# The last stage of a four-layer kernel with its steps in another order on four engines

### Which function is being tuned?

```python
DIM = 128
DEPTH = 6
HEADS = 16
DIM_HEAD = 64
WINDOW = 32
...
def attn_layer(x, Wqkv, qs, ksc, Wo):
    ...
    q = l2norm(q) * qs
    k = l2norm(k) * ksc
    ...
    q = q * cos * scale + rotate_half(q) * sin * scale
    inv = 1.0 / scale
    k = k * cos * inv + rotate_half(k) * sin * inv
    out = local_attention(q, k, v)
    out = out.transpose(0, 2, 1, 3).reshape(b, n, INNER)
    return out @ Wo

def ffn_layer(x, g, bln, W1, b1, W2, b2):
    mu = x.mean(-1, keepdims=True)
    var = ((x - mu) ** 2).mean(-1, keepdims=True)
    xn = (x - mu) / jnp.sqrt(var + 1e-05) * g + bln
    hg = xn @ W1 + b1
    a, gate = jnp.split(hg, 2, -1)
    return a * jax.nn.gelu(gate, approximate=False) @ W2 + b2
for i in range(DEPTH):
    x = attn_layer(shift_tokens(x), Wqkv[i], q_scale[i], k_scale[i], Wo[i]) + x
    x = ffn_layer(shift_tokens(x), ln_g[i], ln_b[i], W1[i], b1[i], W2[i], b2[i]) + x
```

### Which lines change?

The four loops over the visits are written anew. A pass now takes the scores of visit i, the feed-forward part's first half of visit i-1, its second half of visit i-2, and the projections of visit i+1. Both halves of the scores are made one after the other, the keys' rotation is moved behind the sums of squares, the sums are made in two halves (keys, then queries), and the banks are given out anew. GpSimd makes the next round's rotary tables ahead of the clamp and the scaling, where it made them behind both. The second half of the turned probabilities is copied by ScalarE (`turned_back(i, 1)`), where VectorE did it (`second_probs`). The cut diff leaves out most removed lines, which stand in the functions above.

```diff
 SHIFTS = ((slice(0, HALF), 0), (slice(HALF, P), 1))
-K_AT, Q_AT, V_AT = 0, 2, 2
-TURNED_AT = 4
-SCORES_AT = 4, 6
-PROB_AT = 6, 7
-HEADS_AT = 2
-Y_BANK = 0
-MOMENTS_BANK = 1
-GATE_AT, VALUE_AT, SECOND_AT = 0, 1, 0
+Q_AT, K_AT, V_AT = 4, 2, 4
+TURNED_Q_AT, TURNED_K_AT = 2, 6
+SCORES_AT = 2, 0
+PROB_AT = 0, 1
+HEADS_AT = 0
+Y_SLOT = 0, 0
+CENTRED_SLOT = 4, 0
+SECOND_SLOT = 1, 3
+VARIANCE_SLOT = 7, 1
+VALUE_AT, GATE_AT = 6, 7
...
+    def gates(t):
         pe.wait_ge(s["hn"], t)
...
+        for k in range(3):
+            first(t, k, 1)
+    def ungated(t):
+        for k in range(3):
+            first(t, k, 0)
     def second(t):
         w = f.w[VISIT_AT[t][0] % 2]
         pe.wait_ge(s["glu"], 3 * t)
         for k, rows in enumerate(FF_ROWS):
...
+            last = T.matmul(slot(m, *SECOND_SLOT), w.w2[0:rows, k, :], f.gl[k][0:rows, :], start=k == 0, stop=k == 2)
         last.then_inc(s["second"], 1)
...
@@ -1828,87 +1828,88 @@
         if t > EACH:
             pe.wait_ge(s["added"], t - EACH)
...
+        if t > 0:
+            pe.wait_ge(s["v_copied"], t)
+        if has_ffn(t - 2):
+            pe.wait_ge(s["c_copied"], t - 2)
         project(t, Q_AT, 0).then_inc(s["qk_made"], 1)
     def keys(t):
...
+        if t > 0:
+            pe.wait_ge(s["exped"], 4 * t - 2)
+        project(t, K_AT, 1).then_inc(s["qk_made"], 1)
+    def values(t):
+        pe.wait_ge(s["qk_squared"], 2 * t + 2)
+        project(t, V_AT, 2).then_inc(s["v_made"], 1)
+    def turn_queries(t):
+        pe.wait_ge(s["products"], 2 * t + 2)
+        pe.wait_ge(s["rotated"], 2 * t + 1)
+        for k in range(QB):
+            last = T.transpose(slot(m, TURNED_Q_AT + k // 4, k % 4), f.rot[t % 2][:, k * P:(k + 1) * P], m.ident)
+        last.then_inc(s["qk_turned"], 1)
+    def turn_keys(t):
         if has_ffn(t - 2):
...
+        here, after, ffn = 0 <= i < VISITS, i + 1 < VISITS, has_ffn(i - 1)
+        if 1 <= i <= VISITS:
+            outputs(i - 1)
         if here:
...
+            turn_keys(i)
         if ffn:
...
+            pe.wait_ge(s["v_copied"], min(i + 1, VISITS))
+            centre(i - 1)
+        if has_ffn(i - 2):
+            second(i - 2)
+        if here:
+            pe.wait_ge(s["turned"], 2 * i + 2)
+            masks(i, 0)
+            scores(i, 0, range(GROUP))
+            if i >= 1:
+                pe.wait_ge(s["added_y"], i)
+            if has_ffn(i - 2):
+                pe.wait_ge(s["added"], i - 2)
+            masks(i, 2)
+            scores(i, 2, range(GROUP))
         if ffn:
...
+            variance(i - 1)
+        if after:
+            queries(i + 1)
+            keys(i + 1)
+        if ffn:
+            gates(i - 1)
         if here:
...
+            pe.wait_ge(s["exped"], 4 * i + 4)
+            probs(i, 0)
         if ffn:
...
+            ungated(i - 1)
+        if after:
+            values(i + 1)
         if here:
...
+            probs(i, 1)
+            pe.wait_ge(s["v_spread"][i % 2], 16 * v_moves(i))
+            heads(i, 0)
+            heads(i, 1)
+        if after:
+            turn_queries(i + 1)
     pe.wait_ge(s["added"], VISITS - 1)
     for c in range(1, QT):
...
         ss = f.ss[t % 2]
-        act.wait_ge(s["sumsq"], t + 1)
+        act.wait_ge(s["sumsq"], 2 * t + 2)
         A(ss, ss, ACT.Ln, scale=NORM_SHIFT, bias=f.tiny)
         act.drain()
         A(ss, ss, ACT.Exp, scale=-0.5).then_inc(s["rnorm"], 1)
+    def front_keys(t):
+        before = f.kT[1 - t % 2][:, :, P:KEYS] if follows(t) else repeat(f.xa[:, 0:WIN], QB)
+        A(f.kT[t % 2][:, :, 0:WIN], before, ACT.Copy)
     def turned_keys(t):
-        kT = f.kT[t % 2]
-        before = f.kT[1 - t % 2][:, :, P:KEYS] if follows(t) else repeat(f.xa[:, 0:WIN], QB)
-        A(kT[:, :, 0:WIN], before, ACT.Copy)
...
-    def first_probs(t):
-        act.wait_ge(s["p_made"][0], t + 1)
+    def turned_back(t, j):
+        act.wait_ge(s["p_made"][j], t + 1)
         for e in range(2):
             for u in range(2):
-                to, got = f.turned_probs(0, e, u)
+                to, got = f.turned_probs(j, e, u)
                 last = A(to, got, ACT.Copy)
-        last.then_inc(s["p_copied"][0], 1)
+        last.then_inc(s["p_copied"][j], 1)
...
     act.preload_act_table_set(EXP_LN)
...
+    for i in range(-1, VISITS + 2):
+        here, after = 0 <= i < VISITS, i + 1 < VISITS
+        if 1 <= i <= VISITS:
+            turned_back(i - 1, 1)
+        if has_ffn(i - 2):
+            gelus(i - 2)
             act.preload_act_table_set(EXP_LN)
         if here:
...
+            turned_queries(i)
+            turned_keys(i)
+        if has_ffn(i - 1):
+            deviation(i - 1)
+        if here:
+            exponentials(i, 0)
+            exponentials(i, 1)
+        if has_ffn(i - 1):
+            root(i - 1)
+        if after:
+            front_keys(i + 1)
+        if here:
+            exponentials(i, 2)
+            exponentials(i, 3)
+        if after:
+            square(i + 1, "k", K_AT)
+            square(i + 1, "q", Q_AT)
+        if here:
+            turned_back(i, 0)
+        if after:
+            norms(i + 1)
...
+    def rotate(t, j, at):
         layer, c = VISIT_AT[t]
         half = slice(j * INNER, (j + 1) * INNER)
         raw, tab = wide_heads(at), f.tab[layer % 2]
+        if t > 0:
+            dve.wait_ge(s["rotated"], 2 * t - 1 + j)
         if not follows(t):
             dve.wait_ge(s["tables"], layer + 1)
...
+        if j == 1:
+            dve.wait_ge(s["qk_squared"], 2 * t + 1)
+        dve.wait_ge(s["qk_made"], 2 * t + 1 + j)
         V.tensor_tensor(by_heads(f.rot[t % 2][:, half]), raw, tab[:, c:c + 1, 2 * j, :].broadcast_to([P, LH, DH]),
                         ALU.mult)
         to = by_heads(f.sin[:, half])
@@ -2066,9 +2077,10 @@
                                    tab[:, c:c + 1, 2 * j + 1, here].broadcast_to([P, LH, 32]), ALU.mult)
         last.then_inc(s["products"], 1)
...
+    def sums(t, j):
+        dve.wait_ge(s["qk_squared"], 2 * t + 2 - j)
+        V.tensor_reduce(f.ss[t % 2][:, j * LH:(j + 1) * LH], by_heads(f.sq[:, j * INNER:(j + 1) * INNER]), AX, ALU.add)\
+            .then_inc(s["sumsq"], 1)
...
-    def second_probs(t):
-        dve.wait_ge(s["p_made"][1], t + 1)
-        for e in range(2):
-            for u in range(2):
-                to, got = f.turned_probs(1, e, u)
-                last = V.tensor_copy(to, got)
-        last.then_inc(s["p_copied"][1], 1)
...
+            done = V.scalar_tensor_tensor(to, slot(m, *SECOND_SLOT)[rows, :], w.b2[rows, :], f.xb[rows, here], ALU.add, ALU.add)
         done.then_inc(s["added"], 1)
...
+    for i in range(-1, VISITS + 2):
+        here, after = 0 <= i < VISITS, i + 1 < VISITS
         if here:
...
+            rotate(i, 1, K_AT)
+        if 1 <= i <= VISITS:
+            copy_heads(i - 1)
         if here:
...
+            copy_values(i)
+        if has_ffn(i - 2):
+            gated(i - 2)
+        if 1 <= i <= VISITS:
+            add_y(i - 1)
+        if has_ffn(i - 1):
+            copy_centred(i - 1)
+        if has_ffn(i - 2):
+            add_second(i - 2)
         if here:
...
+            maxima(i, 0)
+            maxima(i, 2)
+            reciprocals(i, 0)
+        if after:
+            rotate(i + 1, 0, Q_AT)
         if here:
...
+            reciprocals(i, 1)
+        if after:
+            sums(i + 1, 1)
+            sums(i + 1, 0)
     dve.wait_ge(s["second"], VISITS)
...
         part = slice(j * INNER, (j + 1) * INNER)
         G.tensor_tensor(f.rot[t % 2][:, part], f.rot[t % 2][:, part], f.sin[:, part], ALU.add)
...
+    def clamp(t):
         pool.wait_ge(s["rnorm"], t + 1)
         G.tensor_scalar(f.ss[t % 2], f.ss[t % 2], NORM_MOST, None, ALU.min)
         pool.drain()
...
+    def scale(t, j):
+        r = f.rot[t % 2][:, j * INNER:(j + 1) * INNER].rearrange("p (h d) -> p h d", d=DH)
+        G.tensor_tensor(r, r, spread(f.ss[t % 2][:, j * LH:(j + 1) * LH], DH), ALU.mult).then_inc(s["rotated"], 1)
     def tables(layer):
@@ -2221,22 +2225,26 @@
     for u in range(2):
         G.memset(f.pT_windows[SPAN * u:SPAN * (u + 1), :, :, 1 - u, :], 0.0)
     pool.drain()
...
+    for i in range(-1, VISITS + 1):
+        here, after = 0 <= i < VISITS, i + 1 < VISITS
         if here:
...
+            pool.drain()
+            scale(i, 1)
+        if has_ffn(i - 1):
+            normed_tokens(i - 1)
         if here:
...
+            normalise(i, 0)
+        if after:
+            add_sines(i + 1, 0)
+        if here:
+            normalise(i, 1)
+        if after:
+            layer, c = VISIT_AT[i + 1]
             if c == QT - 1 and layer + 1 < DEPTH:
                 tables(layer + 1)
+            clamp(i + 1)
+            scale(i + 1, 0)
+            add_sines(i + 1, 1)
```

More of the change, by code:

```diff
@@ L1768, in probs, with heads @@
         last.then_inc(s["p_made"][j], 1)
-    def heads(t, first):
-        pe.wait_ge(s["p_copied"][first // 4], t + 1)
-        for i in range(first, first + QB // 2):
+    def heads(t, j):
```

(108 more changed lines are left out.)

25 lines of the change are left out of this document (4 added, 21 removed).

### What did one profiled run look like?

How to read it: one execution, slowest core, us unless ns; L and a number is a source line. 1 busy time by engine, 2 the same in 40 slices (tenths; PEclk the granted TensorE clock), 3 DMA queues, 4 the chain that set the end, 5 groups by cost and what they waited for, 6 DMA issues and landing times.

```text
span 1207.0 us, 25072 instructions; the slowest of 8 cores (1202.7 to 1207.0 us)
## 1 busy us (share of the span) xinstructions
PE 925.7 (77%) x10499; PEld 571.3 (47%) x10499; DVE 680.7 (56%) x1283; ACT 578.4 (48%) x1239; POOL 326.9 (27%) x409
## 2 busy tenths in 40 slices
PE   4576998797765897995789965677778787777775
PEld 4364444576451233444234432456556555555554
DVE  2773104875137995106667735655776677667653
ACT  2753224653228442223256643355556556556653
POOL 1011001012010001005122234454465455546531
PEclk9656997656777988998699987889998999999997
DMA  8000002000000000001131012221322314131210
GB/s 263 2 3 1 1 1 98 4 4 2 1 0 1 1 1 0 1 0 40 59 117 32 25 58 69 50 52 37 126 49 54 122 37 152 41 127 40 63 33 7
DMA packets 14576, 53.46 MB, mean 44 GB/s; under 512 B 2448, under 2 KB 5568, under 8 KB 13568
## 3 DMA queue, kind: packets, MB, share of 16 engines
q1 hardware_dynamic: 13744, 48.63, 13.6%
q10 hardware_dynamic: 720, 3.24, 0.8%
HBM read 31.29 MB, written 1.43 MB: 27 GB/s over the span
## 4 chain that ended last, share of the span: by engine, by line
issue 27%; PE 27%; DVE 19%; POOL 11%; ACT 7%; DMA 3%; DVEq 3%; POOLq 2%; SPq 1%; ACTq 1%
DVE arena L1233 5%; POOL arena L2196 4%; DVE arena L2060 4%; PE ps L1737 3%; POOL arena L2204 3%; PE ps L1789 3%; PE ps L1857 2%; PE ps L1322 2%; PE ps L1866 2%; DVE arena L2065 2%; PE ps L1353 2%; DVEq L2095 2%; DVE arena L2094 2%; POOL arena L2183 2%; ACT arena L1950 2%
## 5 line engine op out<-in xcount | busy, mean ns | idle before, releaser
L2196 POOL TENSOR_TENSOR arena<-arena 128x1024 f32<-128x1024 f32 x38 | 89.7, 2363 | 186.7 <-DVE arena L2065 186.7
L1737 PE MATMUL ps<-arena,pack_tern 128*128 128x512 f32 x228 | 111.7, 621 | 15.2 <-ACT pack_tern L1982 8.1
L827 PE MATMUL ps<-arena,pack_tern 128*128 128x512 f32 x256 | 110.4, 593 | 3.1 <-DVE arena L870 3.1
L249 POOL TENSOR_SCALAR rstd<-mv 128x2 f32<-128x2 f32 (+1 forms) x23 | 5.3, 229 | 360.8 <-DVE mv L222 360.3
L1514 DVE TENSOR_REDUCE arena<-ps 128x1 f32<-128x512 f32 x128 | 82.5, 686 | 34.6 <-PE ps L1322 34.1
L1123 PE MATMUL ps<-arena,pack_const 128*128 128x512 f32 x128 | 68.2, 662 | 23.5 <-DVE arena L1233 23.4
L1962 ACT ACTIVATE arena<-ps,arena 128x64 f32<-128x64 f32 x304 | 66.4, 334 | 37.5 <-DVE arena L2086 37.5
L1460 ACT ACTIVATE arena<-ps 128x1024 f32<-128x1024 f32 x64 | 65.5, 1024 | 37.2 <-PE ps L1341 36.9
L827 PEld LDWEIGHTS ps<-arena,pack_tern 128*128 128x128 f32 x256 | 48.5, 190 | 65.1 <-issue 60.3
L1233 DVE TENSOR_TENSOR_SCAN arena<-arena 128x1024 f32<-128x1024 f32 x32 | 71.4, 2280 | 8.0 <-PE ps L1123 4.4
L2204 POOL TENSOR_TENSOR arena<-arena 128x1024 f32<-128x1024 f32 x38 | 71.6, 1905 | 2.8 <-issue 0.2
(11 more groups left out here) (298 smaller groups left out, 2034.1 us busy)
## 6 DMA issues: line engine op xcount, KB each, us to landing
arena<-arena SPq DMA_DIRECT2D x57, 256.0 KB, 4.0
arena<-in_deep SPq DMA_DIRECT2D x5, 2649.5 KB, 10.9
pack_tern<-in_tern SPq DMA_DIRECT2D x2, 2888.0 KB, 15.2
arena<-arena SPq DMA_DIRECT2D x32, 128.0 KB, 2.3
arena<-scr_k SPq DMA_DIRECT2D x16, 144.0 KB
arena<-in_deep ACTq DMA_DIRECT2D x3, 662.5 KB, 4.7
arena<-in_mod SPq DMA_DIRECT2D x4, 384.0 KB, 7.2
arena<-scr_q SPq DMA_DIRECT2D x16, 72.0 KB
```

The costliest lines, as they stand in the source:

```text
L827: last = T.matmul(m.ps[:, n % 8, :], w[:, k, j * P:(j + 1) * P], src[:, k, cols], start=k == 0, stop=k == HB - 1)
L1737: last = T.matmul(m.ps[:, at + half, :], f.xa[:, f.at(t)], w.wqkv[:, j * INNER + half * BLK:j * INNER + (half + 1) * BLK], start=True, sto ...
L2196: G.tensor_tensor(f.rot[t % 2][:, part], f.rot[t % 2][:, part], f.sin[:, part], ALU.add)
```

### How fast was the old version?

| | before |
|---|---|
| time, median of 3 runs (lowest to highest) | 1214.89 us (1212.94 to 1216.46) |
| time of the profiled execution | 1208.92 us |
| its span, slowest core | 1207.0 us |
| mean granted TensorE clock, slowest core | 0.862 |
| copies of the turned keys (L1950), first and last start | 740.8 and 1170.5 us |
| weights of one round, issue to landing | 10.9 us |
| busy over the span: PE, DVE, ACT, POOL | 925.7, 680.7, 578.4, 326.9 us |

### Faster or slower?

Run time went down by 4.2%.

The changed kernel takes 1162.71 us (median of 4 runs, 1160.44 to 1165.01), beside 1213.91 us of the kernel before on the same chip. The ratio is 0.958, with a 95% interval of 0.9547 to 0.9613: faster by 51 us.

What follows compares the result with a forecast made beforehand. It took a ring of waits across the engines, none of them full, to bound each pass. 3.1 us x 18 = 56 us gained, less about 20 us for tables and late weights, net about 38 us: 1177 us, range 1152 to 1200.

Steps and rivals of the forecast that it cites:

- a ring of waits: Last stage, 18 passes: waits between engines, no full engine, bound a pass of 23.9 us; the new order makes it 20.8.
- what the tables cost: GpSimd, ahead of the clamp: 3.2 us of tables five times, weights 1 to 2 us late in four; 20 us given back.
- TensorE's 306 busy us of 400: Last stage before the change: TensorE busy 18.2 of a pass's 23.9 us at a clock of 0.97, so not filling it.
- GpSimd's 185 us of waiting for the rotation: Last stage before the change: GpSimd idles 184.9 us for VectorE's rotation, read as showing that waits bound a pass.
- clock and handoffs: Each new pass: a little added for lost clock and handoffs, taking the followed 20.3 us to 20.8.
- the prediction's marks: New pass from its first score: rotated queries near 7.2 us, sums 10.4, GpSimd's last scaling 17.7, next first score 20.3.
- TensorE's own list: New pass: TensorE's steps come out at about 20.1 us, nearly even with the 20.3 us followed through the waits.
- the term: Last stage: 3.1 us gained in each of 18 passes, 56 us, before the tables and late weights are taken off.
- The copy to ScalarE: Each pass: the copies moved to ScalarE, 4 x 0.42 us, fit into its idle time.
- The way to the other side: TensorE's strict order meets unmet waits: passes stay at 24 us, tables add 20 us, 1232 us; slower by over 0.3%: 0.09.

### Why was the prediction right, and where it was off?

The prediction said 1177 us, 38 us of gain, and the kernel took 1162.7, 51 us less. Direction and mechanism held: a ring of waits that gets shorter, less what the tables cost. The size of the gain was too small, because the new pass was put too long and the ends of the stage were left out.

**The main cause.** Each pass of the last stage is bound by one ring of waits over all engines, and the new order shortens that ring: a plain pass, one in which GpSimd makes no tables, went from 23.3 or 24.3 us to 19.7 us. Two moves are shown to carry it. First, TensorE's outputs and centring, with VectorE's steps between them, stand no longer behind the first half of the scores, where the next rotation waited for them (in the old chain of waits 1.98 us of outputs, then the projection of the queries and the centring). With this stretch put back between the two halves of the scores the changed kernel took 1282.6 us; that is more than the place on the ring alone, as the run also leaves TensorE idle elsewhere and its mean granted clock at 0.82. With the outputs alone moved ahead of the scores, into a gap of 1.1 us in which TensorE waited for a copy, the old kernel took 1189.0 us (0.976 of its time) and 22.1 us for a pass. Second, the rotation of the keys is done behind the sums, while GpSimd scales the queries: put back ahead of the sums, it brought the changed kernel to 1195.6 us and a plain pass to 22.1 us. The most, 4.9 us, is gained between the queries' rotation and the first scaling (11.6 us before, 6.7 after in the chains of waits), where the maxima and reciprocals of the second half of the scores had stood too. The prediction followed the new ring by its times and did not name which moved step gives how much. The split sums and the new banks were in no run by themselves, so their share is not shown.

**Read rightly: what bounds the kernel.** The prediction took TensorE's 306 busy us of 400 as no limit, and GpSimd's 185 us of waiting for the rotation as the sign of a ring. Afterwards that wait was 14 us (780 to 1120 us), and five steps of GpSimd (2.36, 1.00, 1.91, 2.31 and 1.92 us) make up 9.5 of the ring's 19.7 us.

**The pass, mis-sized.** The prediction followed the ring to 20.3 us and added 0.5 for clock and handoffs: 20.8. At full clock it is 19.7. Against the prediction's marks, counted from the first score at 888.02 us in one plain pass of core 3: the rotated queries end at 6.8 (7.2 forecast), the sums at 9.9 (10.4), the scaled keys at 17.4 (17.7), and the next scores start at 19.7 (20.3). TensorE's own list was put at 20.1 us and "nearly even"; in a stretch at clock 1.00 it is busy 17.8 of 20 us, so 17.5 us of a pass. The durations of its groups in that pass add up to 19.1 us, but they overlap (a projection from 889.99 for 3.60 us, the next group at 893.43), and 1.6 us of the sum are counted twice; where the rest of the 20.1 came from is not known. So at a granted clock of 1.00 TensorE had 2.2 us of a pass to spare, and the two were not nearly even. With 19.7 for the pass the term is 18 x 4.2 = 75 us, not 56, before what follows is taken off.

**The tables, right in kind and nearly in size.** The prediction had 20 us for tables and late weights, ahead of the clamp five times. On core 3 the weights were late in four of the five, by 1.6 to 2.0 us (1 to 2 forecast), and the tables took 2.7 to 3.1 us (3.2). With the tables made one visit earlier, in GpSimd's idle time, the five passes gave 23 us back on core 3 and the kernel took 1147.3 us. What was not foreseen is that TensorE, after idling 3.50 us behind this stall, ran at half its clock: the outputs took 3.34 us instead of 2.05.

**Half a microsecond for clock and handoffs: about right by luck.** It made 9 us in the prediction. On core 3 the mean pass of 21.6 us is 1.9 above the plain one, 34 us over 18 passes; 23 of them are the tables, and 11 are left. The 6th pass has 3.2 of these and the 14th 3.7, the first, the last and three more have the rest. The 6th and the 14th took 22.9 and 23.5 us even with the tables made earlier. In both TensorE stops in the middle of the scores, for 1.8 and 2.7 us, with no wait that the profile shows; in the 14th the eight projections behind the stop took 5.29 us, where they take 3.60 in a plain pass. It stops at the same two products when the tables are made earlier. The cause stays open, and the prediction had neither stop.

**The ends, not counted.** Behind the last pass the kernel gained 3.5 us on core 3, and 35.0 to 36.9 us became 32.1 to 33.8 over the eight cores. Ahead of the first pass core 3 gained 4.2; but this start lies anywhere from 731 to 749 us over the cores of all the runs, so that these 4.2 us are not shown to come from the change. The prediction had nothing for either. So: 75 - 34 + 8 = 49 us, the measured span's 48.9.

**The copy to ScalarE.** The prediction said that it fits into idle time, and gave it no gain of its own. In the old order it costs: alone it made the kernel 2.5% slower, and the chain of waits ran over it and ScalarE's table loads. In the new order it is worth 1.3%: with the copy on VectorE again, ahead of the copy of the heads, the kernel took 1181.8 us. VectorE's rotation, this copy, the heads and the outputs then made a second ring, longer than the first in the pass that was read, and the prediction had not looked for it.

**The way to the other side** (waits taken as met, passes stay at 24 us) did not come about; no pass of the changed kernel on core 3 but the long ones exceeds 23.4 us.

### What carries over to other kernels?

In a software pipeline over several engines, write down the ring (here from one copy of the turned keys to the next) and ask of each step on it whether it feeds the next step or merely stands in an engine's list between two that do; move the second kind into the gaps of the ring, where it can also keep TensorE from idling. Rare work (tables, loads for the next round) belongs into the idle time of its engine, one pass early, and not in front of a step of the ring. A step that costs in the old order can pay in the new one, as the copy on ScalarE did (2.5% slower alone, 1.3% faster with the rest), so parts of a reorder are not to be judged alone.

### What did the runs show of the hardware?

TensorE's clock had a part in several of the missed sizes. After 3.50 us of idling in the changed kernel the granted clock was 0.50, the 1.2 GHz level. With the outputs put back behind the first scores TensorE idled 2.70 us in a pass, the granted clock behind it was 0.53 (1033 to 1036 us), and its mean over 780 to 1200 us was 0.82. In both, products behind the gap took 1.5 to 1.8 times as long. In the kernel before, a pass of 24.3 us had a granted clock of 0.56 while the queries were turned, and the next, of 23.3 us, had 1.00. The Trainium skill, "TensorE: Matmul & The Clock Gate", section "HAM oscillation — how this bites in real kernels", tells of a matmul kernel whose TensorE waits for a DMA between bursts, is throttled again and starts the next burst cold. The trace agrees, with the 3.34 us for 2.05, and here the wait is for GpSimd.

A third value that held for a stretch, between the levels of 1.2 and 2.4 GHz, was 0.81, on cores 6 and 7 of the kernel with the tables made one visit earlier (940 to 1000 us), while cores 4 and 5 of the same die had 1.00. TensorE had not idled more before it: it was busy 17.6 of 20 us on core 7 (900 to 920 us) and 17.8 on core 3, which stayed at 1.00. The Trainium skill, "TensorE: Matmul & The Clock Gate", section "Seeing it yourself", states a limit of 13/16 (0.8125) of the clock for a whole die. The value agrees with it; the die does not, as here only two of its four cores showed it. There TensorE was busy 97% of the time and a pass took 20.4 us, where it takes 19.7 at 1.00. What brings the 0.81 on was not tested.
